# Moving an FFN's preparation into the attention's head steps, with one table load ahead of all four sines

## The chip, the cores and the metric

One kernel runs on 1 core of a Trainium2 chip. The metric is the device time of one execution in microseconds (us). Before the change the median of 3 runs is 1031.08 us (1025.94 to 1031.86); the execution taken by the profiler took 1016.11 us. TensorE (PE) multiplies matrices, VectorE (DVE), ScalarE (ACT) and GpSimd (POOL) do elementwise work, and SyncE (SP) issues every DMA.

## The reference, cut to what matters

Two layers, each an attention and a feed-forward part behind adaptive layer norms, on x of 4 x 512 x 256. The change is about layer 0.

```python
h = _layernorm(x) * (1 + ca) + sa                       # layer 0
x = x + ga * attention(h)        # 16 heads of 128, causal with ALiBi, softmax, 2048 -> 256
h = _layernorm(x) * (1 + cb) + sb
x = x + gb * ffn(h)

def ffn(x):                                              # layer 0
    amp = sigmoid(x @ amp_w + amp_b)
    ph = tanh(x @ ph_w + ph_b) * pi
    h = (cos(ph) + sin(ph)) * amp
    for l in range(2):
        h = layer_norm(h + (h @ ent_w[l] + ent_b[l]) @ ent_pw[l] + ent_pb[l], ln3_g[l], ln3_b[l])
        mod = cos(phase[l]) + sin(phase[l])
        t = einsum('bsd,pdf->pbsf', h, path_w[l]) + path_b[l]
        h = layer_norm(h + sum_p(t * mod), ln4_g[l], ln4_b[l])
    return h
```

Layer 1 (an attention over 256 features and a gated FFN whose weights come from a table of 16 numbers) is not changed.

## The kernel before, in words

The program is a row of blocks. All engines meet at the end of each. Every engine executes its own instructions in the order in which they are written; semaphores are the only link between engines. A float32 product on PE is split into three float16 products (hi*hi, hi*lo, lo*hi), so nearly every tensor exists as a `_hi` and a `_lo` half: ACT rounds to hi, and DVE or POOL forms lo.

**Block 1, layer 0's attention**, runs 64 head steps (`NSTEP`, `run_steps`), number n being head n % 16 of batch n // 16. In a step PE computes the scores of head n (split products of 512, 384, 128 and 256 columns), the queries and keys of the next head, one unit of values, the output product of head n-2 and the context of head n-1. DVE masks the scores, ACT takes the exponential, POOL multiplies by the inverse sum (L707) and forms the low half (L713), SP transposes both halves by DMA, and PE reads them a step later. POOL also prepares the mask of the next head (L693), and DVE decodes layer 1's FFN weights beside it all (L929, L938). Small jobs ride in chosen steps, by tables of step numbers: `STAT_AT` and `COMBINE_AT` (the layer norm's statistics on DVE, followed by POOL's inverse root L453), `SCALE_AT` (ACT), `PIECE_AT` (a quarter of a batch: two PE transposes L1121, two ACT instructions, POOL's low half L500). Before the change they serve the norm of layer 0's attention for batches 1 to 3. Weights arrive as 512 KB chunks in the first 12 steps, and `entwT0` and `entpw0`, 1 MB each, are loaded at step 56. In steps 18, 34 and 50 DVE reads out a finished batch (L941), and POOL adds it to x in the four steps after that (L736).

**Block 2, layer 0's FFN**, begins with a preparation. The second norm (class `LayerNorm`, object `ln1`) goes over all four batches, two at a time. `z(b)` is PE's product of batch b with `amph` (amp and phase weights, 24 matmuls of 512 columns), and `z_act(b)` its four evacuations on ACT by sigmoid and tanh. Since (h @ ent_w) @ ent_pw has nothing nonlinear in it, and the two paths are a sum, each of the four stages becomes one 256 x 256 matrix: `stage_w(i)` forms it on PE (i even: ent_w times ent_pw; i odd: the two paths added by way of a scaled identity), ACT's `weight(i)` copies it and sums its rows, subtracts the mean and rounds it, and `stage_row(i)` makes the bias row, which ACT's `bias_row(i)` and DVE's `row_mean`, `row_lo` finish. The path matrices are first multiplied on POOL by sin(phase + 1/8 turn), which one ACT instruction takes over a 128-partition copy of the four phase rows. After the last `bias_row` ACT loads the table of the sine (L1435) and takes four sines, and DVE and POOL form h from them. cos + sin is sqrt(2) times one shifted sine, so tanh is wrapped to a quarter turn first (an absolute value on ACT, L1392). Then come 16 units, `for u in range(NU)` (L1581): stage u // 4 on batch u % 4, 32 matmuls of 256 columns each; DVE takes statistics, ACT and DVE write the halves, SP transposes them for the unit four later.

**Blocks 3 and 4** are layer 1.

Of the kernel before, what the change touches and what calls it, by code (L numbers as in the profile page):

```python
# [26 lines left out]
P = 128  # L27
# [75 lines left out]
def build(nc, A):  # L103
# [111 lines left out]
    wmod1 = [before(f"wmod1_{i}", [P, KT, 4 * P], F32) for i in range(2)]  # L215
    assert before.pos[0] <= end, before.pos[0] - end
# [12 lines left out]
    gate_rows = nc.dram_tensor("gate_rows", [GCOLS, P], F32, kind="Internal").ap()  # L229

# [186 lines left out]

    NORM_READY = {12: 1, 28: 2, 44: 3}
    STAT_AT = {0: (1, (0, 1, 2, 3))}
# [22 lines left out]
    def ln0_statistics(v, b, tiles):  # L442
        for t in tiles:
            v.bn_stats(stats[:, b * TB + t, :], x[:, b * TB + t, :]).then_inc(s_nstat, 1)

    def ln0_combine(v, b):
        v.wait_ge(s_nstat, (TB + 5) * b + TB)
        combine_stats(v, s_nstat, b, (TB + 5) * b + TB, EPS, nmean0 if b else None).then_inc(s_nvar, 1)

    def ln0_inverse(g, b):  # L450
        tiles = slice(b * TB, (b + 1) * TB)
        g.wait_ge(s_nvar, b + 1)
        g.tensor_tensor(rstd[:, tiles], vareps[:, tiles], mhalf[:, tiles], ALU.pow).then_inc(s_nrstd, 1)  # L453
        if b:
            g.wait_ge(s_nrstd, 2 * b)
            g.tensor_tensor(nmr0[:, tiles], nmean0[:, tiles], rstd[:, tiles], ALU.mult).then_inc(s_nrstd, 1)
# [12 lines left out]
    def ln0_scale(act, b, tiles):  # L469
        act.wait_ge(s_nrstd, 2 * b + 1)  # L470
        if b > 1:
            act.wait_ge(s_nturn, piece_done(b - 1, 3))
# [5 lines left out]
    def ln0_modulate(act, b, p):  # L478
        c = p // 2
        act.wait_ge(s_nturn, piece_done(b, p))  # L480
        act.wait_ge(s_mread, 1)
        if piece_done(b, p) > KT + 2:
            act.wait_ge(s_nlo, piece_done(b, p) - 2)
        act.activation(tq0[1 + p % 2][:, :], norm_bank, ACT.Identity, bias=modT[:, 0, SA + c, b:b + 1],
                       scale=modT[:, 0, CA + c, b:b + 1]).then_inc(s_ntq, 1)

    def ln0_parts(b, p):
        if b > 0:
# [3 lines left out]
    def ln0_hi(act, b, p):  # L492
        src, hi, _ = ln0_parts(b, p)
        act.wait_ge(s_ntq, piece_done(b, p))
        act.activation(hi, src, ACT.Copy).then_inc(s_nhi, 1)

    def ln0_lo(g, b, p):
        src, hi, lo = ln0_parts(b, p)
        g.wait_ge(s_nhi, piece_done(b, p))
# [20 lines left out]
    entwT = [early("entwT0", [P, EC, D], F32)]  # L520
    entpw = [early("entpw0", [P, EC, D], F32)]
    assert early.pos[0] <= WO
# [12 lines left out]
    s_rows2, s_amph = (k.sem(n) for n in ("rows_in", "amph_in"))  # L535
# [62 lines left out]
    with nc.Block() as block:  # L598
        @block.sync
        def _(sp):  # L600
            sp.dma_start(cT[:], A["cT"]).then_inc(s_c, 16)
            sp.dma_start(x[:, 0:TB, :], A["x"][:, 0:TB, :]).then_inc(s_x, 16)
# [20 lines left out]
            def step(n, r, last, **_):  # L623
                if last:
                    return
                if n == 0:
                    sp.wait_ge(s_modp, 3)
                if chunk_of_step(n) is not None and EARLY + 1 < chunk_of_step(n) + 1 < len(chunks):
# [14 lines left out]
                if n == 12:  # L643
                    sp.wait_ge(s_modp, len(MOD_GROUPS))
                    for r0, rn in ((R_PHASE, 4), (R_LN4G, 2)):
                        sp.dma_start(rows[:, r0 - R_PHASE:r0 - R_PHASE + rn, :].rearrange("p r d -> p (r d)"),
                                     bass.AP(tensor=A["rows"].tensor, offset=r0 * D, ap=[[0, P], [1, rn * D]])
                                     ).then_inc(s_rows2, 16)
                    sp.dma_start(amph[:], A["amph"]).then_inc(s_amph, 16)
                if n == NSTEP - 8:  # L650
                    sp.wait_ge(s_wlo, len(chunks))
                    sp.wait_ge(s_nlo, piece_done(B - 1, 3))
                    sp.wait_ge(s_gout, 32)
                    sp.wait_ge(s_obias, 2)
                    sp.dma_start(entwT[0][:], A["entwT"][:, 0]).then_inc(s_ent[0], 16)
                    sp.dma_start(entpw[0][:], A["entpw"][:, 0]).then_inc(s_ent[0], 16)
# [11 lines left out]
        def _(g):  # L668
# [9 lines left out]
                            base=S - P, channel_multiplier=1).then_inc(s_dist, 1)  # L678
            ln0_inverse(g, 0)
# [18 lines left out]
            def step(n, r, b, next_of, boundary, bias, last, **_):  # L698
# [28 lines left out]
                if n in COMBINE_AT:  # L727
                    ln0_inverse(g, COMBINE_AT[n])
                if n == 1:
# [12 lines left out]
        def _(act):  # L742
            act.preload_act_table(ACT.Exp)
            act.wait_ge(s_c, 16)
            act.activation(sig[:], cT[:], ACT.Exp, scale=-1.0).then_inc(s_sig, 1)
            chunk_hi(act, 0)
# [21 lines left out]
            def step(n, r, next_of, out_h, values, last, **_):  # L768
# [38 lines left out]
                if n in SCALE_AT:  # L807
                    ln0_scale(act, *SCALE_AT[n])
                if n == 4:
# [9 lines left out]
        def _(v):  # L819
# [5 lines left out]
            v.tensor_tensor(sil[:], sig[:], cT[:], ALU.mult).then_inc(s_sil, 1)  # L825

# [122 lines left out]
            def step(n, r, b, m, next_of, out_h, values, boundary, last, **_):  # L949
                opening = n == 0  # L950
                if not last:
                    v.wait_ge(s_alibi, n + 1)
                    for i, t in enumerate(QTILES):
                        w = (t + 1) * P

                        if not opening:
# [4 lines left out]
                                               ).then_inc(s_masked, 1)  # L961
                if out_h is not None:
# [206 lines left out]
    path = b2a("path", [P, LE, PWN, KT, D], F32)  # L1169
    brows = b2a("brows", [1, 6, D], F32)  # L1170
# [965 lines left out]
```

## Time and profile before

| what | us |
|---|---|
| median of 3 runs (lowest, highest) | 1031.08 (1025.94, 1031.86) |
| the profiled execution | 1016.11 |
| its span, first to last instruction | 1014.3 |
| block 1, up to the last write of x | 0 to 608.6 |
| preparation of block 2, first instruction to first unit | 608.85 to 691.36 |
| mean granted TensorE clock, share of full | 0.959 |

The profiled execution was quicker than each of the three runs. Its records give durations and waits; a difference worked out from them is carried over to the median. In a row of the trace the first number is the start and the second the busy time in us, `xN` counts instructions, and the bracket tells how long the engine had been idle just before and what released it. Starts of merged rows are those of their first instruction, and a matmul's busy time overlaps the next one, so stretches on PE are taken from start to start. A table by windows gives, for each stretch, its length and then busy time and count of each engine, the granted clock of TensorE (1.00 is 2.4 GHz, 0.50 is 1.2 GHz), and the DMA engines' share.

### The profile page before, as it was taken

How to read it: one execution, taken by the hardware profiler on the slowest of the kernel's cores; microseconds unless marked ns; L12 is line 12 of the kernel's file. 1: busy time of each engine (PE TensorE's matmuls, PEld its weight loads, DVE VectorE, ACT ScalarE, POOL GpSimd, SP SyncE). 2: the span in 40 equal slices, each digit the busy share in tenths (PEclk: the TensorE clock that was granted, in tenths of full speed). 3: DMA queues.
4: the chain of work that ended last, by engine and by line, in shares of the span. 5: the costliest groups of instructions: out<-in, count | busy, mean ns of one | idle time of the engine just before them, and what ended most of it. 6: DMA issues, size and time to landing. Idle time of an engine off the chain costs nothing. (4 is left out here: it accounts for less than half of the span.)

```text
span 1014.3 us, 17118 instructions
## 1 busy us (share of the span) xinstructions
PE 919.0 (91%) x5577; PEld 537.0 (53%) x5577; DVE 758.4 (75%) x1799; ACT 591.8 (58%) x1375; POOL 649.4 (64%) x790
## 2 busy tenths in 40 slices
PE   7999999999999999999998948897994979969998
PEld 5655555555555556555555525454452545634555
DVE  6878998988899888888887889418779745584222
ACT  4788777788777777777776724555330444424221
POOL 2678888999888999888987833406524413555231
PEclk9999999999999999999999987898996899989999
DMA  9556564344444443533455423001860000000001
GB/s 346 149 122 136 138 145 75 67 75 79 79 79 79 79 76 76 79 76 74 78 121 108 79 52 146 1 1 12 169 136 2 1 0 1 0 21 1 22 21 41
DMA packets 206198, 77.11 MB, mean 76 GB/s; under 512 B 198659, under 2 KB 198821, under 8 KB 205094
## 3 DMA queue, kind: packets, MB, share of 16 engines
q1 hardware_dynamic: 206118, 76.12, 34.4%
q8 instruction: 40, 0.66, 0.3%
q14 instruction: 40, 0.33, 0.1%
HBM read 25.74 MB, written 2.11 MB: 27 GB/s over the span
## 5 line engine op out<-in xcount | busy, mean ns | idle before, releaser
L713 POOL TENSOR_TENSOR parts<-prob,parts 128x512 f16<-128x512 f32 (+3 forms) x256 | 247.5, 986 | 14.1 <-ACT parts L779 4.1
L707 POOL TENSOR_SCALAR prob<-prob,sinv 128x512 f32<-128x512 f32 (+3 forms) x256 | 158.5, 619 | 76.3 <-DVE sinv L968 58.0
L788 ACT ACTIVATE prob<-prob,smin 128x512 f32<-128x512 f32 (+3 forms) x256 | 140.5, 550 | 53.8 <-DVE smin L959 53.8
L779 ACT ACTIVATE parts<-prob 128x512 f16<-128x512 f32 (+3 forms) x256 | 120.1, 469 | 59.7 <-POOL prob L707 49.2
L959 DVE CUSTOM_DVE_ANT_0 prob<-bank,alibi 128x512 f32<-128x512 f32 (+3 forms) x256 | 111.1, 486 | 16.1 <-PE bank L99 10.0
L1156 PE MATMUL bank<-turned,v_hi 128*128 128x128 f16 (+3 forms) x512 | 103.2, 301 | 10.6 <-DMA turned<-parts 10.4
L99 PE MATMUL bank<-hT_hi,wqk_hi 128*128 128x512 f16 x256 | 97.7, 382 | 0.4 <-DVE hT_lo L500 0.2
L99 PE MATMUL bank<-hT_lo,wqk_hi 128*128 128x512 f16 x256 | 97.5, 381 | 0.0
L99 PE MATMUL bank<-hT_hi,wqk_lo 128*128 128x512 f16 x256 | 97.5, 381 | 0.0
L888 DVE SCALAR_TENSOR_TENSOR q_lo<-bank,bcol,q_hi 128x512 f16<-128x512 f32 x64 | 47.9, 748 | 47.5 <-ACT q_hi L756 47.2
L929 DVE TENSOR_SCALAR onehot<-idx,entry,lutb 128x1072 f16<-128x1072 f16 x120 | 82.4, 728 | 0.1
L1141 PE MATMUL bank<-wo_hi,ctx_hi 128*128 128x256 f16 x256 | 70.4, 275 | 9.4 <-DVE ctx_lo L964 6.1
L99 PE MATMUL bank<-k_hi,q_hi 128*128 128x512 f16 (+3 forms) x256 | 73.7, 301 | 4.2 <-DVE q_lo L888 3.9
L1156 PE MATMUL bank<-turned,v_lo 128*128 128x128 f16 (+3 forms) x256 | 77.3, 302 | 0.0
L99 PE MATMUL bank<-k_lo,q_hi 128*128 128x512 f16 (+3 forms) x256 | 76.8, 300 | 0.0
L99 PE MATMUL bank<-k_hi,q_lo 128*128 128x512 f16 (+3 forms) x256 | 73.5, 300 | 0.0
L1141 PE MATMUL bank<-wo_hi,ctx_lo 128*128 128x256 f16 x256 | 70.4, 275 | 0.0
L1141 PE MATMUL bank<-wo_lo,ctx_hi 128*128 128x256 f16 x256 | 70.4, 275 | 0.0
L693 POOL TENSOR_TENSOR alibi<-dist,slopes 128x512 f32<-128x512 f32 x64 | 66.4, 1038 | 0.1
L771 ACT ACTIVATE ctx_hi<-bank,bcol 128x512 f16<-128x512 f32 x64 | 43.7, 683 | 32.5 <-PE bank L1156 32.0
L1964 POOL TENSOR_TENSOR mT_lo<-prod,mT_hi 128x512 f32 (+3 forms) x24 | 27.8, 1158 | 50.8 <-ACT mT_hi L1985 50.8
L1156 PEld LDWEIGHTS bank<-turned,v_hi 128*128 128x128 f16 x512 | 45.4, 98 | 27.5 <-DMA turned<-parts 15.4
(282 smaller groups left out, 2418.4 us busy)
## 6 DMA issues: line engine op xcount, KB each, us to landing
stage<-in_wqk SPq DMA_DIRECT2D x8, 512.0 KB, 4.1
turned<-parts SPq DMA_TRANSPOSE x256, 2.8
idx<-in_idx SPq DMA_DIRECT2D x1, 2144.0 KB, 14.2
stage<-in_wv SPq DMA_DIRECT2D x4, 512.0 KB, 6.1
stage<-in_wo SPq DMA_DIRECT2D x4, 512.0 KB, 4.1
gate<-gate_rows SPq DMA_DIRECT2D x4, 512.0 KB, 4.4
entwT<-in_entwT SPq DMA_DIRECT2D x2, 1024.0 KB, 7.3
entpw<-in_entpw SPq DMA_DIRECT2D x2, 1024.0 KB, 9.6
```

Of the source, the lines that this page charges most:

```text
L99: ins = pe.matmul(out, a, b, start=(i == 0), stop=(i == len(terms) - 1), **kw)
L693: g.tensor_tensor(alibi[slot][:], dist[:], slopes[:, ds(head, 1)].broadcast_to([P, S]), ALU.mult).then_inc(s_alibi, 1)
L707: g.tensor_scalar(part, part, sinv[:, t:t + 1], PS, ALU.mult, ALU.mult).then_inc(s_norm, 1)
L713: g.tensor_tensor(prob_part(1, t), prob[:, SOFF[t]:SOFF[t] + (t + 1) * P], prob_part(0, t), ALU.subtract).then_inc(s_plo0, 1)
L771: act.activation(ctx_hi[:], ctx_bank[:, :], ACT.Identity, bias=bcol[:, ds(2 * H + out_h, 1)]).then_inc(s_chi, 1)
L779: act.activation(prob_part(0, t), prob[:, SOFF[t]:SOFF[t] + (t + 1) * P], ACT.Copy).then_inc(s_phi0, 1)
L788: act.activation(part, part, ACT.Exp, bias=smin[:, t:t + 1], scale=-1.0, accum_out=ssum[:, t:t + 1]).then_inc(s_exp, 1)
L888: v.scalar_tensor_tensor(q_lo[:], q_bank[:, :], bcol[:, ds(head, 1)], q_hi[:], ALU.add, ALU.subtract).then_inc(s_qlo, 1)
L929: v.tensor_scalar(out, idx16[:, r * DCHUNK:(r + 1) * DCHUNK], entry[:, ds(m, 1)], lutb[:, 1 + part, ds(m, 1)], ALU.is_equal, ALU.mult).the ...
L959: v.tensor_tensor_reduce(prob[:, SOFF[t]:SOFF[t] + w], score_out[t], alibi[r % 2][:, S - w:S], 1.0 / (WS * WS), 3e38, ALU.add, ALU.min, sm ...
L1141: ins = pe.matmul(oa[t // 2][:, (t % 2) * D:(t % 2 + 1) * D], ch[:, t * P:(t + 1) * P], wh[:, out_h, :], start=(out_first and t % 2 == 0 a ...
L1156: ins = pe.matmul(ctx_bank[:, j * P:512], vp[:, slot, j, col:col + HD], turned_part(part, j), start=(j == 3 and i == 0), stop=(j == 0 and ...
```

## The change

- **Norm of the FFN.** The tables of the steps now serve seven norms (`NORMS`): layer 0's attention for batches 0 to 3 and the FFN's for batches 0 to 2. Those five that ride late start at steps 8, 17, 26, 38 and 54 (`NORM_FIRST`), with two tiles a step. Batch 3's FFN norm stays in block 2, in its own short code.
- **Phases.** The sine of the phases is taken at the very start over a 4 x 256 tile, which adds two table loads (sine, then exponential again) and a wait of POOL and of SP for it. SP writes the four rows to memory at step 0 and reads them back over 128 partitions at step 14.
- **Paths.** `path` is loaded at steps 12 and 13 (1 MB in all, formerly at the head of block 2). POOL multiplies (8 x 128x256), adds the two paths (4 x 128x256) and adds the identity (4 x 128x128) in steps 17 to 49 (`PATH_AT`), so `stage_w(1)` and `stage_w(3)` are gone from PE.
- **amph.** Its high half is formed by ACT in step 36, its low half by DVE in step 49.
- **Loads.** `entwT0` and `entpw0` come in halves at steps 61 and 62 in place of step 56.
- **Block 2.** PE begins with `z(0)`. The four `z` use banks so that only `z_act` of the batch before is waited for, ACT's absolute value is replaced by two DVE instructions (`wrap`), centring a matrix goes from ACT to DVE, the matrices are prepared in the order 1, 3, 0, 2, and all sigmoid and tanh evacuations stand ahead of one table load with the four sines behind it. The bias rows of stages 2 and 3 follow behind the sines. POOL's products of gate and norm 4 stand ahead of the sines' low halves.

```diff
+    NORMS = ((0, 0), (0, 1), (0, 2), (0, 3), (1, 0), (1, 1), (1, 2))
     NORM_READY = {12: 1, 28: 2, 44: 3}
+    NORM_FIRST = {2: 8, 3: 17, 4: 26, 5: 38, 6: 54}
-    for nb in (2, 3):
-        first = 16 * nb - 20
-        STAT_AT.update({first + i: (nb, (i,)) for i in range(4)})
-        COMBINE_AT[first + 4] = nb
-        SCALE_AT.update({first + 5 + i: (nb, (i,)) for i in range(4)})
-        PIECE_AT.update({first + 9 + i: (nb, i) for i in range(4)})
+    for seq, first in NORM_FIRST.items():
+        STAT_AT.update({first + i: (seq, (2 * i, 2 * i + 1)) for i in range(2)})
+        COMBINE_AT[first + 2] = seq
+        SCALE_AT.update({first + 3 + i: (seq, (2 * i, 2 * i + 1)) for i in range(2)})
+        PIECE_AT.update({first + 5 + i: (seq, i) for i in range(4)})
+
+    PATH_AT = {17: (0, "product", 0, 0), 26: (0, "product", 0, 1), 27: (0, "product", 1, 0), 28: (0, "product", 1, 1),
+               29: (0, "sum", 0), 30: (0, "sum", 1), 38: (1, "product", 0, 0), 39: (1, "product", 0, 1),
+               40: (1, "product", 1, 0), 41: (1, "product", 1, 1), 42: (1, "sum", 0), 47: (1, "sum", 1),
+               48: (0, "identity"), 49: (1, "identity")}
+    AMPH_HI_AT, AMPH_LO_AT = 36, 49
...
@@ block 1, SP
                 if n == 0:
                     sp.wait_ge(s_modp, 3)
+                    sp.wait_ge(s_ph, 5)
+                    sp.dma_start(sine_rows, turn4[:]).then_inc(s_phout, 16)
+                    sp.wait_ge(s_phout, 16)
...
-                if n == NSTEP - 8:
...
+                if n in (61, 62):
+                    sp.wait_ge(s_vmm, VALUE_UNITS)
+                    part = slice((n - 61) * EC // 2, (n - 60) * EC // 2)
+                    sp.dma_start(entwT[0][:, part, :], A["entwT"][:, 0, part, :]).then_inc(s_ent[0], 16)
+                    sp.dma_start(entpw[0][:, part, :], A["entpw"][:, 0, part, :]).then_inc(s_ent[0], 16)
@@ block 1, ACT
             act.activation(sig[:], cT[:], ACT.Exp, scale=-1.0).then_inc(s_sig, 1)
+            act.preload_act_table(ACT.Sin)
+            act.wait_ge(s_ph, 3)
+            act.activation(turn4[:], turn4[:], ACT.Sin, scale=-TWO_PI).then_inc(s_ph, 1)
+            act.preload_act_table(ACT.Exp)
...
@@ block 2, ACT
+            weight(1)
+            weight(3)
+            z_act(0)
+            for c in range(KT):
+                act.wait_ge(s_ltq, c + 1)
+                act.activation(hT_hi[:, c, last_tokens], tq1[:, c, :], ACT.Copy).then_inc(s_lhi, 1)
+            weight(0)
+            z_act(1)
+            weight_hi(1)
+            weight_hi(3)
+            weight_hi(0)
+            z_act(2)
+            bias_row(0)
+            bias_row(1)
+            z_act(3)
+            weight(2)
+            act.preload_act_table(ACT.Sin)
             sine(0)
-            for b in range(1, B):
-                sine(b)
-                sine_hi(b - 1)
-            sine_hi(B - 1)
+            sine(1)
+            sine_hi(0)
+            sine(2)
+            sine_hi(1)
+            sine(3)
+            sine_hi(2)
+            weight_hi(2)
+            sine_hi(3)
+            bias_row(2)
+            bias_row(3)
@@ block 2, PE, stage_row(i)
-                pe.wait_ge(s_wc, KT * (i + 1))
+                pe.wait_ge(s_wc, weight_done(i))
+                pe.wait_ge(s_browm, 2)
+                if i % 2:
+                    pe.wait_ge(s_rf, i)
...
@@ block 2, PE, the order
+            z(0)
+            for c in range(KT):
+                for t in range(TB):
...
+                    ins = pe.transpose(bank[6 + c][:, t * P:(t + 1) * P], xq1[:, t, c * P:(c + 1) * P], ident[:, :])
...
             stage_w(0)
-            ln1.tensor(pe, 0)
-            pe.wait_ge(s_alo, 1)
-            z(0)
-            ln1.tensor(pe, 1)
             z(1)
-            stage_w(1)
-            pe.wait_ge(s_path, 32)
+            z(2)
             stage_row(0)
-            z(2)
-            stage_w(2)
             stage_row(1)
             z(3)
-            stage_w(3)
+            stage_w(2)
             stage_row(2)
             stage_row(3)
-            pe.wait_ge(s_act2, 4 + 4 * B)
@@ block 2, DVE
+            def wrap(b):
...
+                v.tensor_scalar(wrapped[:], th, 0.75, -2.0, ALU.is_gt, ALU.mult).then_inc(s_wrap, 1)
+                v.wait_ge(s_wrap, 2 * b + 1)
+                v.scalar_tensor_tensor(th, wrapped[:], 0.25, th, ALU.add, ALU.add).then_inc(s_wrap, 1)
```

ACT, the end of the preparation of block 2. The names behind "waits" are semaphores: `wrapped` is DVE's or ACT's wrapping of tanh, `bias_row_psum` PE's bias row. Before the change:

```order
L1421 ACTIVATE brow_hi<-wrow 1x256 [waits bias_row_centred]
L1417 ACTIVATE wrow,rsum<-bank 1x256 [waits bias_row_lo,bias_row_psum]
L1419 ACTIVATE wrow<-wrow,rmean 1x256 [waits bias_row_mean]
L1421 ACTIVATE brow_hi<-wrow 1x256 [waits bias_row_centred]
L1435 ACT_TABLE_LOAD
L1439 ACTIVATE tanh<-tanh,quarter_turn 128x2x512 [waits wrapped] x2
L1445 ACTIVATE hT_hi<-sigm 128x512 [waits sine_times] x2
```

And with it:

```order
L1483 ACTIVATE wst_10708,wsum<-bank 128x256 [waits stage_w_psum]
L1483 ACTIVATE wst_10708,wsum<-bank 128x256
L1530 ACT_TABLE_LOAD
L1506 ACTIVATE tanh<-tanh 128x2x512 [waits wrapped] x2
L1512 ACTIVATE hT_hi<-sigm 128x512 [waits sine_times] x2
L1506 ACTIVATE tanh<-tanh 128x2x512 [waits wrapped]
L1512 ACTIVATE hT_hi<-sigm 128x512 [waits sine_times] x2
L1506 ACTIVATE tanh<-tanh 128x2x512 [waits wrapped]
L1512 ACTIVATE hT_hi<-sigm 128x512 [waits sine_times] x2
L1491 ACTIVATE wst_hi<-wst_10708,gcols 128x256 [waits stage_w_centred] x2
L1512 ACTIVATE hT_hi<-sigm 128x512 [waits sine_times] x2
L1498 ACTIVATE wrow,rsum<-bank 1x256 [waits bias_row_lo,bias_row_psum]
```

The table load follows the copy of stage 2's matrix, and the last two bias rows (L1498) now stand behind the last high half of the sines (L1512), where they stood ahead of the load.

PE, the end of the preparation, with the change (before it the same place read alike, but for a matrix made from `path` ahead of it and without `bias_row_copied`, which is ACT's first instruction of the bias row before):

```order
L1625 MATMUL bank<-entpw_10704,cols 1x256 [waits bias_rows,stage_w_centred]
L1625 MATMUL bank<-entpw_10704,cols 1x256 x7
L1625 MATMUL bank<-brows,ident 1x256
L1625 MATMUL bank<-wst_10708,cols 1x256 x2
L1625 MATMUL bank<-brows,ident 1x256 [waits bias_row_copied,bias_rows,stage_w_centred]
L1625 MATMUL bank<-brows,ident 1x256
L1625 MATMUL bank<-path,cols 1x256 x2
L1674 MATMUL bank<-wst_hi,hT_hi 128x256 [waits bias_row_lo,stage_w_lo,z_act,sine_lo1,sine_lo]
```

The last bias row of PE waits for ACT's L1498, which is behind all four sines, and the first unit (L1674) is queued behind it.

POOL, the end of head step 28, with the change (the first three rows and the last stand there before it too, as L713 and L693):

```order
L767 TENSOR_TENSOR parts<-prob,parts 128x384
L767 TENSOR_TENSOR parts<-prob,parts 128x128
L767 TENSOR_TENSOR parts<-prob,parts 128x256
L477 TENSOR_TENSOR rstd<-vareps,mhalf 128x4
L480 TENSOR_TENSOR nmr_113<-nmean_112,rstd 128x4
L790 TENSOR_TENSOR path<-path,rows 128x256
L747 TENSOR_TENSOR alibi_119<-dist,slopes 128x512
```

Three instructions are new between the low half of this head and the mask of the next. Step 40 has the same three.

## Rows read from the trace of the kernel before

**Rows 1.** Page, section 1: busy time, share of the span, instructions
```profile
PE 919.0 (91%) x5577; PEld 537.0 (53%) x5577; DVE 758.4 (75%) x1799; ACT 591.8 (58%) x1375; POOL 649.4 (64%) x790
```
**Rows 2.** By windows: heads, preparation, units; length, busy, clock, DMA share, GB/s
```profile
core 0: us, PE busy (x) PEld busy (x) DVE busy (x) ACT busy (x) POOL busy (x), PEclk, DMA share, GB/s
174.00:313.00 139.00, 137.55 (x879) 81.42 (x878) 122.81 (x301) 105.48 (x268) 122.79 (x154) 1.00 0.43 77
608.85:691.36 82.51, 65.13 (x281) 37.61 (x281) 43.21 (x100) 46.08 (x89) 22.95 (x21) 0.85 0.12 45
691.36:750.00 58.64, 56.12 (x394) 31.04 (x395) 46.32 (x131) 20.62 (x49) 31.89 (x38) 0.94 0.58 111
```
**Rows 3.** By windows, single head steps: 11, 18, 31, 39 and 57
```profile
129.13:138.26 9.13, 8.79 (x56) 4.87 (x55) 9.13 (x20) 7.22 (x17) 8.14 (x10) 1.00 0.58 83
191.07:201.06 9.99, 8.62 (x56) 4.97 (x55) 9.99 (x23) 7.56 (x19) 8.92 (x12) 1.00 0.41 67
304.36:312.81 8.45, 8.45 (x55) 5.03 (x54) 7.76 (x20) 6.27 (x16) 7.32 (x10) 1.00 0.40 78
374.64:383.32 8.68, 8.68 (x58) 5.29 (x57) 7.15 (x19) 7.02 (x18) 7.58 (x10) 1.00 0.48 77
530.18:540.79 10.61, 9.09 (x56) 4.80 (x55) 6.23 (x18) 5.74 (x15) 6.20 (x9) 1.00 0.94 222
```
**Rows 4.** By lines, 24 to 590 us: riders of the head steps; busy, mean ns
```profile
L500 POOL TENSOR_TENSOR hT_lo<-tq,hT_hi 128x256 f16<-128x256 f32 x12 | 8.0, 670 | 0.0
L444 DVE BATCH_NORM_STATS2 stats<-x 128x6 f32<-128x256 f32 x12 | 4.6, 403 | 0.0
L453 POOL TENSOR_TENSOR rstd<-vareps,mhalf 128x4 f32<-128x4 f32 x3 | 4.0, 1340 | 0.0
```
**Rows 5.** Timeline of PE, block 2
```profile
624.79 0.58 PE L99 MATMUL bank<-hT_hi,amph_hi 128*128 128x512 f16 x1 [2.19 <-issue]
...
632.45 1.04 PE L326 MATMUL bank<-ident,xnq 128*128 128x128 f32 x8
...
648.97 4.26 PE L1539 MATMUL bank<-entpw,cols 128*1 128x256 f32 x16
...
653.68 0.39 PE L99 MATMUL bank<-hT_hi,amph_hi 128*128 128x512 f16 x1
...
658.87 3.62 PE L1513 MATMUL bank<-entpw,entwT 128*128 128x256 f32 x16
...
666.32 1.02 PE L1539 MATMUL bank<-brows,ident 1*1 1x256 f32 x4
...
691.36 0.37 PE L1581 MATMUL bank<-wst_hi,hT_hi 128*128 128x256 f16 x1 [8.69 <-issue]
...
711.89 0.40 PE L1581 MATMUL bank<-wst_hi,fT_hi 128*128 128x256 f16 x1 [1.73 <-DMA fT_lo<-xn_lo]
```
**Rows 6.** Timeline of ACT: the first weights, and block 2
```profile
8.44 1.06 ACT L407 ACTIVATE wqk_hi<-stage 128x1024 f16<-128x1024 f32 x1 [5.70 <-DMA stage<-in_wqk]
...
675.78 0.38 ACT L1402 ACTIVATE wst<-bank 128x256 f32<-128x256 f32 x1 [0.30 <-PE bank L1519]
...
684.61 1.28 ACT L1435 ACT_TABLE_LOAD   x1
685.91 2.19 ACT L1439 ACTIVATE tanh<-tanh,quarter_turn 128x1024 f32<-128x1024 f32 x2
...
695.51 1.23 ACT L1445 ACTIVATE hT_hi<-sigm 128x512 f16<-128x512 f32 x2 [1.54 <-DVE sigm L1674]
```
**Rows 7.** Timeline of DVE: combining in step 32, and block 2
```profile
318.16 1.14 DVE L346 TENSOR_SCALAR nmean<-half_var 128x4 f32<-128x4 f32 x1
...
319.39 0.17 DVE L349 SCALAR_TENSOR_TENSOR vareps<-half_var 128x4 f32<-128x4 f32 x1
...
619.23 1.22 DVE L1632 SCALAR_TENSOR_TENSOR amph_lo<-amph,amph_hi 128x1024 f16<-128x1024 f32 x1
```
**Rows 8.** Timeline of POOL: the paths' products in block 2
```profile
641.87 5.11 POOL L1334 TENSOR_TENSOR path<-path,turnm 128x512 f32<-128x512 f32 x4
```

More of the change, by code:

```diff
@@ L519, in build @@
     early = layout(EXTRA)
-    entwT = [early("entwT0", [P, EC, D], F32)]
-    entpw = [early("entpw0", [P, EC, D], F32)]
-    assert early.pos[0] <= WO
+    path = early("path", [P, LE, PWN, KT, D], F32)
+    assert early.pos[0] <= EXTRA + 2 * KT * CHUNK * 4
+    amph_hi, amph_lo = (layout(EXTRA + (2 * l + 1) * KT * D * 4)(f"amph_{part}", [P, 2, KT, D], F16)
+                        for l, part in enumerate(("hi", "lo")))
+    entry0 = layout(WV)
+    entwT = [entry0("entwT0", [P, EC, D], F32)]
+    entpw = [entry0("entpw0", [P, EC, D], F32)]
+    assert entry0.pos[0] <= EXTRA
     tail = layout(st1.pos[0])
@@ L728, in step @@
                     ln0_inverse(g, COMBINE_AT[n])
+                if n in PATH_AT:
+                    l, what, *at = PATH_AT[n]
+                    if what == "product":
+                        p_, c = at
+                        g.wait_ge(s_path, 16 * (l + 1))
+                        g.wait_ge(s_rows2, 32)
+                        piece = path[:, l, p_, c, :]
+                        g.tensor_tensor(piece, piece, rows[:, l * PWN + p_, :], ALU.mult).then_inc(s_pathm, 1)
+                    elif what == "identity":
+                        g.wait_ge(s_pathm, 12)
+                        for c in range(KT):
+                            piece = path[:, l, 0, c, c * P:(c + 1) * P]
+                            g.tensor_tensor(piece, piece, ident[:], ALU.add).then_inc(s_pathm, 1)
+                    else:
+                        g.wait_ge(s_pathm, 6 * l + 4)
+                        piece = path[:, l, 0, at[0], :]
+                        g.tensor_tensor(piece, piece, path[:, l, 1, at[0], :], ALU.add).then_inc(s_pathm, 1)
                 if n == 1:
@@ L808, in step @@
                     ln0_scale(act, *SCALE_AT[n])
+                if n == AMPH_HI_AT:
+                    act.wait_ge(s_amph, 16)
+                    act.wait_ge(s_pathm, 6)
+                    act.activation(amph_hi[:], amph[:], ACT.Copy, scale=WS).then_inc(s_ahi, 1)
                 if n == 4:
@@ L1254, in gain_col, with weight_done, z_bank @@
         return (None, 0, LE * KT, KT)[i]
+    W_ORDER = (1, 3, 0, 2)
+    LASTB = B - 1
+    last_tokens = slice(LASTB * S, B * S)
+    def weight_done(i):
+        return KT * (W_ORDER.index(i) + 1)
     def w_bank(i):
-        return bank[4 + i % 2]
+        return bank[4 + i // 2]
+    def z_bank(b, j):
+        return bank[(0, 1, 2, 3)[j] if b < LASTB else (2, 3, 6, 7)[j]]
     b3 = layout(w3.pos[0])
```

415 lines of the change are left out of this document (227 added, 188 removed).

## The prediction, made before the change was run

> **What bounds the kernel now.** I read the page's busy times first. PE is busy for 91% of the span, no other engine for more than 75% [rows 1]. The average hides that the stages differ, so next comes the table by windows. Among the head steps PE is busy for 137.55 of 139.00 us at full clock: what is put there on another engine is free as long as it does not hold PE up, and what is put on PE costs its own time. In the 82.51 us between the meeting of the engines and the first unit PE is busy for 65.13 at a clock of 0.85, and everything else is less than 60% busy [rows 2]. That stretch waits. Then single head steps, to see what a rider costs, and the timelines of PE and ACT for the preparation.
>
> Single steps show [rows 3]: a plain one (31) takes 8.45 us, all of it PE's, with DVE at 7.76 and POOL at 7.32. One with a quarter of a norm (39) takes 8.68, again all PE's: its two transposes are paid, the work on ACT and POOL is not. Step 11, in which DVE still rounds weights, takes 9.13 with DVE busy throughout; step 18, with the read-out, 9.99 with DVE busy throughout; step 57, after 2 MB of loads, 10.61, with PE, DVE and POOL all idle for part of it and the DMA engines at 0.94.
>
> **Part 1: the preparation, now 82.5 us.** Its new length is the longest way through PE and ACT. From the meeting on, PE's order is:
> - z(0). PE comes there idle, as it came to the first z before, which took from 624.79 to 632.45 = 7.7 us at the low clock first; at full clock a z takes 658.87 - 653.68 = 5.2 [rows 5].
> - eight transposes, 1.0 [rows 5]
> - stage_w(0), 666.32 - 658.87 = 7.5 [rows 5]
> - z(1), z(2), z(3): 15.6
> - stage_row(0), 653.68 - 648.97 = 4.7, and stage_row(1), two groups like the 1.02 at 666.32: 1.9 [rows 5]
> - stage_w(2), 7.5
>
> Together 45.9. Between them I find no wait that lasts: each z needs only evacuations that are over by then, two matrices come ready from the head steps, and ACT keeps up, with some 0.65 us per evacuation (two roundings of this size take 1.23 [rows 6]) against PE's 5.2 / 4 = 1.3 us per bank of a z. DVE's centring and wrapping (two instructions on 128x1024, about 0.7 and 1.2 us; the nearest row is the 1.22 [rows 7]) lie beside PE's 5.2 us per z.
>
> Then it is ACT's turn, and PE waits for it: weight(2), two instructions of 0.38 and two readings of sums, 0.8; the table load, 1.3; from the first sine to the last high half 685.91 to 696.74, 10.8 [rows 6]. The two roundings that now stand ahead of the last high half fit into the 1.54 us that ACT waits there [rows 6]. PE uses this time for stage_row(2). But its stage_row(3) waits for the bias row before it, which ACT reaches behind the sines: 0.5 for that instruction, then eight matmuls, 1.9 at full clock and 3.8 at the low one, which I take since PE has been idle for some 7 us (it had been idle for 8.69 ahead of the first unit [rows 5], and those matmuls ran at 0.37 to 0.42 us apiece). The first unit starts at 45.9 + 0.8 + 1.3 + 10.8 + 0.5 + 3.8 = 63.1, in place of 82.5: **19.4 us less**. Before, the first unit could start while sines 3 and 4 were under way; that overlap is lost, and is in this sum.
>
> Behind it: the first unit no longer has the slow clock, the bias row has (1.6). POOL's eight products of gate and norm stood ahead of the first inverse root and now stand earlier, DVE is not late with sines any more, so the halves of unit 0 come in time: the wait of 1.73 ahead of unit 4 goes, and with it the low clock behind it, worth about 1 to 2.5 (the difference between a z at either start) [rows 5]. I take 2.5 for the clock at both places together, and 1.7: 4.2. **Part 1 gives 23.6**, bounds 15 (half of the second piece, and 6 us of waits that I overlooked) to 26.
>
> **Part 2: the head steps.** What rides there now, and where it isn't covered:
> - Twelve more quarters of a norm: 0.23 each on PE [rows 3]. Two fall into the last steps, where PE waits anyway. +2.2 (0 to 2.8).
> - Three more norms' statistics (12 x 0.40 [rows 4]) and combinings on DVE. In a plain step DVE has 0.7 us to spare. But the first of them now falls on steps 8 to 10, where DVE is full like step 11: 1.6 for the statistics, and a combining, in which one instruction on 128x4 took 1.14 us beside POOL instead of some 0.2 [rows 7], about 1.7 in all; less 1.2 that was free or was paid in steps 12 to 16 before: +2.1 (0.5 to 3.5). In step 18 two statistics take the place of the backlog that the combining in step 16 left: 0.
> - POOL: low halves, 12 x 0.67, and inverse roots, 3 x 1.34 [rows 4], with 0.2 for each negative mean; products and sums of paths, twelve of half the size of those in the trace [rows 8], 5.11 / 8 = 0.64 each; identities 4 x 0.3. POOL has about 0.7 free in a step. One rider fits; 2.2 us in steps 28 and 40 don't, and the queue that this leaves works off by about 0.1 a step: +0.8 (0 to 4).
> - amph's low half, 1.2 on DVE [rows 7] in step 49, and the read-out in step 50 behind it: +1.0 (0 to 2). Its high half fits in ACT's 2 us.
> - Loads: the 2.2 of step 57 [rows 3] go; the halves at 61 and 62 meet the last transposes, whose way is bare: +1.2. Paths and rows at 12 to 16 are 1 MB more in pieces of 0.5: nothing, POOL's and PE's reading of transposes has slack. Together -1.0 (-2 to +2).
> - Start: SP issues one more DMA ahead of x, 0.3. The two table loads on ACT lie in the 5.7 us in which it waits for weights [rows 6], the phases in DVE's and POOL's waits for x, SP's wait for the rows' way to memory ends before the second step: 0.
> - Lag at the end of the last norm (steps 56 to 62): +0.6.
>
> Sum +6.0, bounds +2 and +14.
>
> **Result.** -23.6 + 6.0 = -17.6. The profiled execution took 1016.11, so 998.5; the median of the runs shown lies 15 us higher, and I carry the difference over: 1031.08 - 17.6 = **1013.5 us**.
>
> **A rule against it.** Row 318.16 [rows 7] shows a tiny DVE instruction last 1.14 us while POOL forms a low half. The Trainium skill (SBUF — State Buffer, "Who interferes with whom") says why: the second port pair of VectorE is GpSimd's only one, and who comes second waits for the whole of the other's instruction. By that rule nearly each added POOL instruction (two inputs) could hold DVE up for its length, and Part 2 would be three times as dear; the trace agrees with the rule in this row, but steps with a low half on POOL stay at 8.68 [rows 3]. It is the second rival below.
>
> **Rivals.**
> 1. More: no backlog forms in the head steps and the loads cost nothing, so Part 2 is +2 and Part 1 at its bound of 26, with 2 to 4 more from units that never wait. -28: 1003. Chance 0.08.
> 2. Contention: each of the 12 low halves and 16 path instructions, and the statistics beside them, costs PE 0.4 us. For it: POOL at 88% among the heads and the 1.14 us. Against it: step 39. 28 x 0.4 = 11 on top: -6.5, 1024.5. Chance 0.09.
> 3. The units start later: an evacuation or a load (`entwT1`) holds a z or stage_w(2), or the sines' chain stretches; half of the 23.6 is lost: -6, 1025. Nothing in the rows speaks for it but the number of new links. Chance 0.08.
> 4. Slower: the head step is one ring (mask, exponential, inverse sum, POOL, query and key halves, scores), and all riders on POOL and DVE lengthen it. POOL's 8.0 + 4.6 + 7.7 + 1.2 = 21.5, DVE's 4.8 + 3 + 1.2 = 9.0, PE's 2.8: 33 against 23.6, 1041. It needs more than 23.6 of the 33 bare; steps 20 to 40, which had the same riders already, had almost none bare. Chance 0.03.
> 5. The forecast, 1009 to 1018: 0.72.
>
> Forecast and rival 1, and the nearer parts of 2 and 3, give 1003 to 1023 for 8 times in 10. A measurement can tell about 1% here: faster means below 1020.8, slower above 1041.4. Faster: 0.72 + 0.08 and little of rivals 2 and 3 = 0.82; same 0.15; slower 0.03.
>
> **What would show it.** The first unit some 63 us behind the meeting, with PE idle some 7 us ahead of its last bias row and ACT's table load at +47. No wait over 1 us ahead of unit 4. Plain steps at 8.45, those with a quarter at 8.68, steps 8 to 11 about 2 us longer together, 29 and 41 somewhat over 8.5, step 57 at 8.5. It is wrong if many steps between 26 and 50 take 9 us, or if the first unit starts later than +70.

## The result, and the profile after

With the change the kernel takes 996.25 us in the median of four executions (992.41 to 1002.19), in place of 1028.51 (1024.27 to 1031.86) for the kernel before on the same chip. The ratio is 0.969, 95% interval 0.963 to 0.976. Later runs gave 0.976 (0.971 to 0.981): 997.98 us in the median of six. A ratio leaves out executions over 1.5% above the fastest of their kernel, a median is over all of them. The direction was as forecast. The time lies 7 us below the range's lower end and 17 below the forecast.

The two profiled executions tell another story. They took 1016.11 and 997.69 us, 18.4 apart, where the sum said 17.6. So the rows come first, and then the question where the median's other 7 to 14 us come from.

The page, busy times:

```profile
PE 911.7 (92%) x5553; PEld 531.4 (53%) x5553; DVE 753.4 (76%) x1799; ACT 594.6 (60%) x1394; POOL 650.1 (65%) x809
```

By windows, the changed kernel, columns as in [rows 2]: head steps (139 us of them), the preparation from its first instruction to the first unit, and the units over the same length:

```profile
177.00:316.00 139.00, 136.89 (x877) 81.30 (x876) 126.85 (x310) 107.58 (x275) 128.46 (x165) 1.00 0.42 81
613.07:677.57 64.50, 55.47 (x232) 28.42 (x233) 34.89 (x69) 33.37 (x68) 14.39 (x15) 0.87 0.12 42
677.57:736.21 58.64, 58.64 (x429) 33.16 (x429) 42.21 (x138) 21.32 (x54) 23.31 (x29) 0.98 0.64 119
```

Against [rows 2], PE is about as busy among the heads (136.89 in place of 137.55), although POOL has gone from 122.79 to 128.46. The preparation is 64.5 us in place of 82.51. The units have no wait at all: PE is busy for 58.64 of 58.64.

Single head steps of the changed kernel (10, 11, 39, 44, 49, 50 and 57):

```profile
122.98:133.12 10.14, 8.62 (x55) 4.96 (x54) 10.11 (x26) 8.18 (x20) 9.13 (x11) 1.00 0.61 155
133.12:141.75 8.63, 8.62 (x54) 4.96 (x55) 8.63 (x20) 5.96 (x15) 7.96 (x9) 1.00 0.56 72
378.06:386.52 8.46, 8.46 (x56) 5.03 (x54) 7.46 (x20) 6.28 (x16) 7.37 (x10) 1.00 0.40 78
421.01:429.68 8.67, 8.67 (x57) 5.29 (x56) 7.70 (x20) 7.16 (x20) 8.14 (x11) 1.00 0.39 76
464.94:474.38 9.44, 8.69 (x55) 4.88 (x54) 8.43 (x20) 5.72 (x15) 7.10 (x11) 1.00 0.36 70
474.38:484.69 10.31, 8.61 (x54) 4.95 (x55) 10.31 (x23) 6.72 (x18) 9.70 (x14) 1.00 0.40 66
537.17:545.83 8.66, 8.63 (x56) 4.93 (x55) 7.69 (x19) 5.91 (x16) 7.82 (x12) 1.00 0.46 78
```

A plain step is 8.46 (39, which had a quarter before), one with a quarter 8.67 (44, full on PE). Steps 10 and 50 are DVE's, busy throughout. Step 57 has lost its load, against 10.61 in [rows 3].

PE in the preparation, the rows that answer to [rows 5]:

```profile
613.11 0.58 PE L99 MATMUL bank<-hT_hi,amph_hi 128*128 128x512 f16 x1 [5.94 <-PEq L639]
...
620.84 1.04 PE L1632 MATMUL bank<-ident,xq 128*128 128x128 f32 x8
621.71 3.62 PE L1600 MATMUL bank<-entpw,entwT 128*128 128x256 f32 x16
...
644.30 1.02 PE L1625 MATMUL bank<-brows,ident 6*1 6x256 f32 x4 [0.65 <-ACT wrow L1498]
...
662.33 3.61 PE L1625 MATMUL bank<-entpw,cols 128*1 128x256 f32 x16 [1.78 <-DVE wst L1726]
...
673.98 1.86 PE L1625 MATMUL bank<-brows,ident 6*1 6x256 f32 x4 [6.57 <-ACT wrow L1498]
...
677.57 0.39 PE L1674 MATMUL bank<-wst_hi,hT_hi 128*128 128x256 f16 x1
```

ACT, from the table load to the bias row that PE waits for, answering to [rows 6]:

```profile
661.44 1.28 ACT L1530 ACT_TABLE_LOAD   x1
662.74 2.00 ACT L1506 ACTIVATE tanh<-tanh 128x1024 f32<-128x1024 f32 x2
...
672.25 1.23 ACT L1512 ACTIVATE hT_hi<-sigm 128x512 f16<-128x512 f32 x2 [0.73 <-DVE sigm L1759]
673.39 0.36 ACT L1498 ACTIVATE wrow<-bank 1x256 f32<-1x256 f32 x1
```

The table load is at +48.4, PE idles 6.57 us ahead of its last bias row, and the first unit starts at +64.5. Forecast were 47, some 7, and 63.1.

The clock is at its lower level for the first 5.82 us behind that wait, which takes in the bias row and 2.2 us of the first unit:

```profile
673.98:679.80 5.82, 5.82 (x18) 1.77 (x19) 2.76 (x7) 2.31 (x6) 0.46 (x1) 0.50 0.01 3
```

### The profile page after: what moved, and what is told of

It is laid out like the page before. It is cut to its first block and busy times, and to the rows that moved or that the text cites. A ratio compares the mean times of both kernels' runs of the same rounds, so it can differ in the third digit from the quotient of the medians.

```text
span 995.9 us, 17148 instructions
## 1 busy us (share of the span) xinstructions
PE 911.7 (92%) x5553; PEld 531.4 (53%) x5553; DVE 753.4 (76%) x1799; ACT 594.6 (60%) x1394; POOL 650.1 (65%) x809
## 5 line engine op out<-in xcount | busy, mean ns | idle before, releaser
L761 POOL TENSOR_SCALAR prob<-prob,sinv 128x512 f32<-128x512 f32 (+3 forms) x256 | 154.9, 605 | 65.3 <-DVE sinv L1063 44.9
```

The lines of the kernel that those rows point to most:

```text
L761: g.tensor_scalar(part, part, sinv[:, t:t + 1], PS, ALU.mult, ALU.mult).then_inc(s_norm, 1)
```

## The experiments

**What differs between a profiled execution and the median.** The first step was to run both kernels again, unchanged.

> The kernel before, unchanged, to be profiled once more. The forecast's two parts stand in the two profiled executions almost as worked out (first unit 64.5 us behind the first instruction of block 2 in place of 82.5, head steps 4.2 longer, units and the rest 4.6 shorter: -18.4 in all, forecast -17.6), and yet the medians differ by 32 us. Theory A, a quick draw: the profiled execution of the kernel before (1016.11) was an unusually quick one; this one will take 1022 to 1032, with the 8 to 15 us more spread over waits for transposes or weights in the head steps, or as a lower clock (under 0.950 in place of 0.959). Theory B, the profiler's own effect: a profiled execution of this kernel is quicker than an unprofiled one; then this one is at 1014 to 1018 again, while the timed ones stay at 1024 to 1032.

Measured: 12 executions from 1015.58 to 1032.81 us, median 1022.26. The traced one took 1017.93, which is in theory B's range and not in theory A's. But four of the other eleven were quicker still, from 1015.58, where theory B had all of them at 1024 to 1032. So not every execution is longer for want of a trace: as it was put, theory B falls too. A weaker form of it stays open. With the three traces that follow below, all five traced executions of the kernel before took 1016.1 to 1018.9 us, and of 61 untraced ones only 18 are so quick or quicker. Each execution comes with its span and its mean granted clock, and the two go together. Over 65 executions of the kernel before (on three chips, one of 3300 us left out) the time goes from 1012.65 us at 0.965 to 1036.69 at 0.941; the median is 1021.8, the middle half 1017.9 to 1025.5. The correlation is -0.93, with 8.3 us for 0.01 of clock. What theory A says of the clock stands: an execution draws its clock, and its time with it. A mean of 0.939 over 1031 us is some 126 us at half speed, one of 0.965 over 1011 us some 71 us (estimates from spans and clocks on record).

> The changed kernel, unchanged. Theory A: its runs spread by about as much as those of the kernel before (1%, 992 to 1002 so far), and the ratio of the two stays at 0.968 to 0.972, 29 to 33 us. Theory C, chance: with more runs the ratio goes to 0.982, the 18 us of the two profiled executions.

Measured: 992.52 to 1001.29, median 997.98, clocks 0.961 to 0.970. With the first four: 10 executions, median 996.9, spread 9.8 us against 24. So 1021.8 - 996.9 = 25 us is the change's worth, between theory C's 18 and the 32 of the first medians. The first four of the kernel before are not among the 65; with them the median is 1022.6, and the worth 26 us. The first medians lay higher for the kernel before alone: all four were at 1024.27 or more, where 24 of the 65 are. Whether that was chance or something in that first set of runs isn't shown.

Two more traces of the kernel before, for where the clock is lost:

> The kernel before once more, for its trace. Over 29 executions so far its time goes from 1015.6 to 1032.8 us and its mean granted clock from 0.960 to 0.939, the longer the lower; the changed kernel's goes from 992.5 to 1002.2 and from 0.970 to 0.961. Theory A1: what differs from one execution to the next is how long the clock stays low behind PE's waits in block 2 (behind the wait of 8.69 us ahead of the first unit it was 3.6 us in one trace and 17.1 in the other). Then, if this is one of the longer executions (over 1020), it differs from the first trace by less than 3 us up to the first instruction of block 2, and by the rest between there and the end of block 3's projections, in stretches at the low clock. Theory A2: the head steps differ (waits for transposes); then the start of block 2 moves by as much as the end.

> A second draw of the same, with the same two expectations: by A1 the head steps take within 3 us of the first trace's and the low stretches behind the first unit make up the rest; by A2 it is the heads.

Measured: 1018.71 and 1018.91, neither of them over 1020, so A1's case did not come up. The first instruction of block 2 starts 4.8 us later than in the first trace (613.7 in place of 608.9), of which 3.0 lie in head steps 0 to 62 and 1.2 ahead of them, so A1's "less than 3 us" does not hold. The units differ by as much, from 74 to 78 us. What stands out among them is one stretch. From the first unit on, by windows, of the second trace of the kernel before:

```profile
693.35:710.50 17.15, 17.15 (x73) 7.72 (x74) 11.48 (x23) 4.94 (x9) 12.44 (x15) 0.51 0.05 10
```

The same of the third trace:

```profile
692.34:711.40 19.06, 19.06 (x81) 8.54 (x81) 12.62 (x25) 6.12 (x13) 14.33 (x17) 0.51 0.07 14
```

A row of PE from the second trace, 12 us behind the start of the first unit (at full clock such a row reads 0.27):

```profile
705.28 0.42 PE L1581 MATMUL bank<-wst_hi,hT_lo 128*128 128x256 f16 x1
```

PE is busy for all of 17 and 19 us, and the clock stays at its lower level, 1.2 GHz. In the trace on which the forecast was built that stretch was 3.6 us behind the first unit, and 3.6 behind unit 4. In the fourth trace it was 13.1. Such a stretch costs half of its length, but the transposes then come in time for unit 4, whose wait of 1.73 is gone: the units take only 1 to 3.5 us more in these three traces than in the first.

**Filling the first wait.** The edit, in the kernel before:

```diff
             pe.wait_ge(s_act2, 4 + 4 * B)
+            for _ in range(34):
+                pe.matmul(bank[7][:, :], amph_hi[:, 0, 0, 0:P], amph_hi[:, 0].rearrange("p c d -> p (c d)"), start=True, stop=True)
```

> The kernel before with 34 products of 128x512 (0.216 us each, 7.3 us together) into an unused bank in PE's wait of 8.69 us ahead of the first unit; nothing else is changed and nothing reads them. By A1 the clock is then up when the units start: the first unit begins at the same time, units 0 to 3 take 17.3 us in place of 20.5 to 24.7, the median falls by 5 to 9 us (from 1023 to 1014 to 1018), the spread from 17 us to under 12 and the clock's lowest value rises over 0.945. By A2, or if the clock's loss lies elsewhere in block 2, median and spread stay.

Measured: median 1018.93 (1015.97 to 1028.71), against 1021.31 for the kernel before beside it; ratio 0.999 (0.996 to 1.002). The first unit started at full clock and the spread shrank from 20 to 13 us, but the median fell by only 2.4: theory A1 promised 5 to 9. The trace, of the execution of 1028.71 us, says why (windows: units 0 to 3, then 24.56 us from unit 4 on, then the rest of the units):

```profile
694.26:714.14 19.88, 17.34 (x129) 9.79 (x129) 17.61 (x38) 6.59 (x13) 16.43 (x20) 1.00 0.18 34
714.14:738.70 24.56, 24.56 (x105) 11.01 (x105) 12.29 (x41) 6.27 (x16) 8.02 (x11) 0.51 0.66 140
738.70:776.40 37.70, 37.70 (x281) 21.42 (x280) 30.69 (x94) 11.38 (x27) 11.55 (x13) 1.00 0.58 105
```

And PE's row at unit 4:

```profile
714.14 0.28 PE L1583 MATMUL bank<-wst_hi,fT_hi 128*128 128x256 f16 x1 [2.54 <-DMA fT_lo<-xn_lo]
```

In this execution the stretch stands behind the other wait, 2.54 us ahead of unit 4.

**Filling both.** As above with 36 products, and ahead of unit 4:

```diff
                 else:
+                    if u == B:
+                        pe.wait_ge(s_xh, TB)
+                        pe.wait_ge(s_xl, TB)
+                        for _ in range(12):
+                            pe.matmul(bank[0][:, :], amph_hi[:, 0, 0, 0:P], amph_hi[:, 0].rearrange("p c d -> p (c d)"), start=True, stop=True)
                     pe.wait_ge(s_fT[b], 32 * st)
```

> The kernel before with both of PE's waits among the units filled: 36 products of 128x512 ahead of the first unit, and 12 ahead of unit 4 (behind the low halves of unit 0), which nothing reads. With the first wait alone filled, the traced execution (1028.7 us) had its low clock behind the other: 24 us at 0.54 from unit 4 on, which had waited 2.54 us, with PE busy for all of it. Theory A3: each wait of PE of 2 us and more there is one chance for such a stretch. Then with both filled units 0 to 15 run at full clock in the trace (71 to 73 us from first to last in place of 74.5 to 82), the median falls to 1010 to 1014 and the spread of 12 executions under 10 us. Rival A4: the low clock is drawn by what PE did before (the whole preparation, with its waits of 5 and 4 us and its own low stretch of 29 to 34 us), not by the last wait. Then the stretch turns up elsewhere in the units and the median stays at 1017 to 1021.

Measured: 12 executions from 1012.03 to 1018.67, median 1013.66, clocks 0.962 to 0.967; the kernel before beside it 1015.89 to 1036.69, median 1022.6; ratio 0.993 (0.989 to 0.996). In the trace the units run from 692.04 to 764.1, 72 us, at full clock:

```profile
692.04:712.09 20.05, 20.04 (x141) 10.89 (x141) 17.77 (x38) 6.60 (x13) 16.60 (x20) 1.00 0.18 36
712.09:729.72 17.63, 17.34 (x128) 9.80 (x129) 13.96 (x46) 6.28 (x16) 9.98 (x13) 1.00 0.96 190
```

Products that nobody reads make the kernel before 8 to 9 us quicker in the median and take 14 of the 21 us of its spread. Set beside the long trace with one wait filled (span 1026.8 against 1011.8 us), 10.0 of the 15 us lie from the first unit to the start of the last products, 2.2 ahead of it and 2.8 behind. A3's forecast is borne out, and A4's falls. As a rule A3 is too simple, though. Waits of 1.73 and 1.50 us ahead of unit 4 have 3.6 and 3.7 us at the low clock behind them, and the changed kernel keeps a wait of 6.57 us just ahead of its units: in all five traces that have this wait the clock is back 6 to 7 us behind it, and its ten executions spread by less than 10 us. Which waits draw a long stretch stays open.

**A wait put back.** The converse, in the changed kernel:

```diff
                 else:
+                    if u == B:
+                        pe.wait_ge(s_rs, B)
                     pe.wait_ge(s_fT[b], 32 * st)
```

> The converse: the changed kernel with a wait put back ahead of unit 4, where PE waits for the inverse root of unit 3 (about 3.5 us behind unit 3's last product, and then 0 for the transposes). By A3 the execution gets 3.5 us longer by the wait and up to 12 more in those executions in which the clock stays low behind it: median 1002 to 1010 in place of 997, spread 15 to 20 us in place of 9, the lowest clock under 0.955. By A4 it is 3.5 us and the spread of the changed kernel: 996 to 1006, median 1000.

Measured: 995.75, 996.26, 996.67, 1010.04, 1014.69 and 1015.58 us, at clocks of 0.966 three times and 0.952, 0.947, 0.947. The median is 1003.36, as A3 said. In the trace, of a short execution, the wait was 2.42 us (expected 3.5), and the clock stayed at full speed behind it:

```profile
696.38 0.28 PE L1676 MATMUL bank<-wst_hi,fT_hi 128*128 128x256 f16 x1 [2.42 <-POOL rstd L1450]
```

So with one wait of 2.4 us three executions stay among those of the changed kernel, and three take 13 to 19 us more than its median. So it is this wait that brings the long executions, as A3 says, and two of the three lose more than it said (3.5 and up to 12 more): the spread is back at 20 us, as the kernel before has it. That they lose it right behind this wait is inferred from their clocks; at unit 4 only the trace with one wait filled shows such a stretch in place.

> The kernel before for a fifth trace. Four so far: 1016.1, 1017.9, 1018.7 and 1018.9 us, with 3.5 + 3.6, 16.9, 18.9 and 13.1 us at the low clock behind the first unit. By A3 an execution of over 1025 has its low stretches longer still or at both places (unit 0 and unit 4), and the head steps within 3 us of the others.

Measured: 1017.15 us, with 3.4 us low behind unit 0 and 3.7 behind unit 4. The first unit's side of A3 is thus seen in five traces, but none of them is of an execution over 1019 us. How much the longest ones lose is known by their clocks alone, and where isn't shown.

**The riders' price.** The changed kernel with `piece[:, 0:2]` in place of `piece` in POOL's path instructions:

> The changed kernel with POOL's sixteen path instructions of the head steps cut to two columns each, so that the four stage matrices are left unformed and only the place and the waits of the riders remain. The forecast priced them, with the inverse roots, at 0.8 us (0 to 4). The traces of the changed kernel show step 31 at 9.6 (8.45 before), 47 at 9.5 and 49 and 50 at 9.4 and 10.3. If POOL's backlog makes them so, steps 31 and 47 fall to 8.7 and 8.5 and 49 and 50 (where DVE's low half of amph rides) by half; together 2 to 3 us less. If they stay, it is DVE's or the norm's work.

Measured: steps 0 to 62 take 561.3 us in place of 563.1; 1.2 of it lies in steps 1 and 2 at another clock (below), which leaves 0.6 for the sixteen instructions. Steps 49 and 50 fall by 0.8 together (expected was half of 2.2), and others rise a little. Steps 31 and 47 stay at 9.3: the path instructions aren't their cause. In the changed kernel's step 31 PE waits for the transposition:

```profile
315.44 0.50 PE L1251 MATMUL bank<-turned,v_hi 128*128 128x384 f16 x2 [0.76 <-DMA turned<-parts]
```

The kernel before has such steps too, of 9.3 to 9.7 us, at 15, 22, 38, 45 and 59; the changed one has them at 22, 31, 38, 47 and 54 (9.1 to 10.1). What sets their rhythm stays open; they moved, and didn't become more.

The longer start, by moving SP's wait for the sine rows' way to memory from step 0 to 14:

```diff
                     sp.dma_start(sine_rows, turn4[:]).then_inc(s_phout, 16)
-                    sp.wait_ge(s_phout, 16)
...
                 if n == 14:
+                    sp.wait_ge(s_phout, 16)
```

> The changed kernel, but SP waits for the rows of sines to have been written at step 14, where it reads them back, and not in step 0. Step 1 takes 12.50 us in place of 10.64 before the change. If SP's wait held up the transposes of step 0 there, step 1 falls by 1.5 to 1.9 us. If the longer start is from the phases' way over DVE, ACT and POOL instead, it stays at 12.5.

Measured: step 1 stays at 12.50, but neither reason holds, for the kernel before takes 12.50 for it as well in its second trace. Step 1 there:

```profile
34.80:47.30 12.50, 12.50 (x67) 7.48 (x68) 9.39 (x31) 8.11 (x19) 10.65 (x15) 0.77 0.37 85
```

And of the kernel with light paths:

```profile
34.39:44.57 10.18, 10.18 (x67) 6.65 (x68) 8.14 (x29) 6.70 (x18) 8.50 (x12) 0.96 0.43 104
```

PE is busy for all of both; the granted clock is 0.77 and 0.96. So the clock is drawn here too.

**A kernel with earlier units.** PE's wait of 6.57 us (the row at 673.98) is for a row that only stage 3 needs. On ACT the table load goes straight behind `z_act(3)` and `weight(2)` behind `sine_hi(1)`, on DVE `weight_centre(2)` behind `sine_lo(1)`, and the bias rows 2 and 3 go behind the first units:

```diff
@@ PE
-            stage_row(2)
-            stage_row(3)
             for u in range(NU):
                 st, b = stage_of(u)
+                if u in (1, 2):
+                    stage_row(u + 1)
@@ ACT, behind xn_hi of unit u
+                if u == 0:
+                    bias_row(3)
```

> The changed kernel with the table of the sine loaded straight behind the last tanh, stage 2's matrix copied on ACT between the sines, and the bias rows of stages 2 and 3 on PE behind the first and second unit. If the reading of the preparation holds (PE idle 1.78 and 6.57 us, and two rows at the low clock for 1.9 too much, all because the units are queued behind rows that only stages 2 and 3 need), the first unit starts at the end of stage 2's matrix, about 660.5 in place of 677.6, the rows cost their 7 us later, and the whole is 8 to 10 us quicker than the changed kernel. The rival: the sines on DVE and ACT are the bound; then units 1 to 3 wait for halves and only 2 to 4 us are left.

Measured: 988.02 us (983.21 to 991.53), against 997.98 for the changed kernel beside it; against the kernel before 0.966 (0.961 to 0.971). Preparation, units 0 to 3 with the rows between them, the other units:

```profile
612.20:659.90 47.70, 47.04 (x202) 26.19 (x202) 25.85 (x56) 27.01 (x53) 10.50 (x13) 0.90 0.15 56
659.90:684.90 25.00, 24.32 (x159) 11.91 (x158) 19.25 (x47) 12.24 (x31) 10.98 (x12) 1.00 0.17 33
684.90:736.80 51.90, 51.74 (x385) 29.40 (x384) 42.35 (x132) 16.08 (x39) 19.04 (x22) 1.00 0.74 140
```

47.7 in place of 64.5, and 25.0 in place of 18.2: -16.8 + 6.8 = -10.0, as in the medians. In units 0 to 3 PE waits for one thing only, 0.65 us for ACT's bias row: the sines on DVE and ACT hold no unit.

With two riders moved as well (`NORM_FIRST = {2: 11, ...}`, `AMPH_LO_AT = {49: 0, 52: 1}`, one half in each):

> The kernel with early units (988.0 us), and two riders moved in the head steps: the second batch's norm starts at step 11 in place of 8, and the low half of amph is split over steps 49 and 52. In the changed kernel steps 8 to 11 are 1.3 us longer together than before the change (a full DVE, and a combining of which one instruction took 1.12 us), 49 is 1.0 and 50 1.2 longer. If these are the riders' price, steps 8 to 11 fall back by 1.3, of which up to 1 comes back in steps 12 and 13, and 49 and 50 together by 1 to 1.5: 1.5 to 2.5 us less, under what the timing can tell, but plain in the trace. If DVE is full at 11 to 13 as well, nothing is gained there.

Measured: 987.54 us (983.00 to 988.65), the same as without. Step 10 falls from 10.14 to 8.45, but 11, 13 and 15 rise to 9.77, 9.15 and 9.53; steps 8 to 20 take 117.1 us in place of 115.8. Step 49 falls to 8.83 and 52 rises from 8.53 to 9.00. DVE is as full where the norm went, busy for 9.77 of 9.77 us in step 11 and 9.12 of 9.15 in step 13: of the two places tried neither is free.

## Why the prediction was wrong

| step of the sum | forecast | the two profiled executions |
|---|---|---|
| first unit, behind the first instruction of block 2 | -19.4 | -18.0 |
| first unit to the end of the span | -4.2 | -4.6 |
| block 1 | +6.0 | +4.2 |
| sum | -17.6 | -18.4 |
| median, from 1031.08 | 1013.5 | 996.25 |

The sum of -18.4 beside -17.6 is in part luck. The trace of the forecast was the quickest of five, at 1016.1; all five average 1017.8, and the two of the changed kernel, 997.7 and 994.4, average 996.0. That is 21.7 apart.

**Part 1** was right in mechanism and size, but for one point: "the first unit no longer has the slow clock" is wrong, since its first 2.2 us have it. The 1.4 us that the first unit came later are mostly z(3), which began at the low clock (6.3 us from start to start in place of 5.2), and PE's 0.65 for ACT's bias row.

**Part 2** came out at 4.2 of its 6.0 in this pair, but how much of it is real a pair can't tell. In the five traces of the kernel before block 2 begins at 608.9 to 613.8 us, 611.7 in the mean; in the two of the changed kernel at 613.1 and 614.2, which is 1.4 to 2.5 later. Either way it was too dear. Quarters cost 0.22 each, as said. Steps 8 to 11 cost 1.3 (forecast 2.1, with the steps behind them), and the row that the forecast counted on is there: an instruction of the combining on DVE, on 128x4, took 1.12 us beside one of POOL, which began at 129.02 and took 2.01.

```profile
129.93 1.12 DVE L349 TENSOR_TENSOR half_var<-stats 128x4 f32<-128x4 f32 x1
```

```profile
129.02 2.01 POOL L767 TENSOR_TENSOR parts<-prob,parts 128x512 f16<-128x512 f32 x1
```

Step 57 gave 1.95 (2.2), 61 and 62 cost 0.1 together (1.2), 49 and 50 cost 2.2 (1.0). Steps 28 and 40 cost nothing. What looked like the start's price, 1.0 ahead of the first scores and 1.2 in steps 1 and 2, is within what the kernel before does from trace to trace. The second rival, 0.4 us for each added POOL instruction, would be 6.4 us for the sixteen path instructions; 0.6 refutes it for these.

**The step that failed** is the last one: "the median of the runs shown lies 15 us higher, and I carry the difference over". Those 15 us were not a constant beside the kernel. 9.3 of them belong to the three runs of the first set alone (1031.1 against a median of 1021.8 over 65). The other 5.7 go with a lower clock, and the second step that failed, a term of Part 1, is where the clock was mis-sized: "2.5 for the clock at both places together". It came from the quickest of five traces, with 3.6 us low behind each wait; three of the four later ones have 13 to 19 us low behind the first unit, half of it lost. These waits stand in the very stretch that the change rebuilds. The filled kernel measures the term, by medians: 8.1 us (1021.8 - 1013.7), in place of 2.5.

With both put right the sum is 1021.8 - 17.6 + 2.5 - 8.1 = 998.6, where the measured median is 996.9. So of the 17.3 us between the forecast and 996.25, 9.3 are the base, 5.6 the clock behind the waits, and the last 2.4 are not assigned. This reckoning was made with the results known. The term of 8.1 rests on medians alone: in the traces the units of the kernel before take 74 to 78 us and those of the filled one 72, which is 2 to 6 us. The range failed with the same step, since both of its ends hung on the carried 15 us. The first rival's "2 to 4 more from units that never wait" named the place and missed the size.

## What to carry to other kernels

If the timed runs lie over 1% above the profiled execution, the trace lacks something that the median has: look for it (each run's granted clock, a second trace) before a difference is carried over, and ask whether the change touches it. A short wait of PE between busy stretches can cost more than its length (here 2.4 us of wait, and 13 to 19 us in three of six executions); order PE's queue so that what only later stages need doesn't stand ahead of the next products, and if a wait can't go, filling it with idle products is worth a try.

## What the hardware showed that was not expected

- After a wait of PE of 8.7 us the clock came back within 4 us in two traces of one kernel, and in three others stayed at 1.2 GHz for 13 to 19 us; after a wait of 2.54 us it stayed there for 24 us, and after one of 2.42 us it did not fall at all. PE was busy throughout. The Trainium skill (TensorE: Matmul & The Clock Gate, "Part 1: The HAM clock gate") says that the number of slow matmuls at a kernel's start varies from run to run. The traces show such a variation behind waits in the middle of a kernel. The same section of the Trainium skill puts the penalty of the ramp under 1% of a typical kernel; here filling two waits gives 0.7% back, and the spread of one kernel is 2.4%.
- Steps 1 and 2 of the heads together take 20.3 us in one trace and 21.7 in another of the same kernel. PE waits for 0.14 us in them in the first and not at all in the other, and the longer one has two stretches at 1.2 GHz there in place of one. A third trace has full clock in both and takes 20.5 us, of which PE waits for 1.65.
